# Neighbour sums: all twelve picked pairs of a span copied by ScalarE, none by VectorE

**Profile.** The page is one execution under the profiler, slowest core; times in us unless marked ns, Lnnn a source line. Parts: engine busy times, 40 slices in busy tenths (PEclk is TensorE's granted clock), DMA queues, the critical chain, the costliest instruction groups (busy, mean ns, idle before and its releaser), DMA issues. The chain is left out here.

```text
span 5379.8 us, 152230 instructions
## 1 busy us (share of the span) xinstructions
PE 4535.3 (84%) x46690; PEld 3163.4 (59%) x46690; DVE 4347.7 (81%) x13787; ACT 2381.3 (44%) x6306; POOL 3234.5 (60%) x3352
## 2 busy tenths in 40 slices
PE   4588888888888888749995999989899995799995
PEld 2355555555555555427774777764677773577773
DVE  6588888888888888779996888865788886788886
ACT  6344444444444444544442444436444444444442
POOL 0477777777777777550001777761677773677771
PEclk9666666666666666557776999999999997999996
DMA  5544444444444444453334444444444445544446
GB/s 160 148 124 125 125 125 126 126 125 126 125 125 125 125 125 125 109 157 92 91 91 136 134 136 137 132 105 136 141 137 132 138 137 141 161 138 138 132 138 168
DMA packets 547982, 701.69 MB, mean 130 GB/s; under 512 B 216594, under 2 KB 431171, under 8 KB 547708
## 3 DMA queue, kind: packets, MB, share of 16 engines
q0 software_dynamic: 151440, 361.73, 25.9%
q1 hardware_dynamic: 396444, 338.77, 21.2%
HBM read 632.68 MB, written 67.40 MB: 130 GB/s over the span
## 5 line engine op out<-in xcount | busy, mean ns | idle before, releaser
L742 POOL DMA_INDIRECT at_kv<-kv_tab,at_idx x1568 | 1532.4, 977 | 482.1 <-issue 474.8
L2106 POOL DMA_INDIRECT ag_spill<-g_tab,ag_idx x1008 | 977.7, 970 | 830.4 <-DMA ag_idx<-spill_tab 529.1
L2291 ACT ACTIVATE ag_msg<-ag_pair 128x768 bf16<-128x768 f32 x1152 | 871.8, 808 | 1236.9 <-PE ag_pair L2221 1214.1
L2230 PE MATMUL ag_sum<-ag_hot,ag_msg 128*128 128x224 bf16 x10368 | 1095.7, 260 | 0.0
L2230 PEld LDWEIGHTS ag_sum<-ag_hot,ag_msg 128*128 128x128 bf16 x10368 | 950.5, 98 | 184.5 <-issue 183.5
L2143 DVE TENSOR_SCALAR ag_hot<-iota_win,ag_node 128x224 bf16<-128x224 bf16 x4032 | 832.4, 290 | 0.0
L2221 PE MATMUL ag_pair<-xs,ag_pick 128*32 128x384 bf16 x13824 | 675.9, 331 | 63.9 <-DVE ag_pick L2133 63.9
L2112 POOL DMA_INDIRECT ag_spill<-g_tab,ag_idx x576 | 556.0, 965 | 175.5 <-issue 163.3
L2160 DVE CAST ag_msg<-ag_pair 128x768 bf16<-128x768 f32 x576 | 547.6, 951 | 98.6 <-PE ag_pair L2221 96.5
L2221 PEld LDWEIGHTS ag_pair<-xs,ag_pick 128*32 128x32 bf16 x13824 | 319.9, 97 | 283.3 <-issue 84.7
L2133 DVE TENSOR_SCALAR ag_pick<-ag_pick,iota_p 128x1024 bf16<-128x1024 bf16 x432 | 223.4, 517 | 238.0 <-DMA ag_pick<-slot_tab 238.0
(11 more groups left out here) (336 smaller groups left out, 8223.1 us busy)
## 6 DMA issues: line engine op xcount, KB each, us to landing
ag_pick<-slot_tab SPq DMA_DIRECT2D x144, 768.0 KB
rk_hi_bc<-hi_tab SPq DMA_DIRECT2D x48, 832.0 KB
ag_spill<-g_tab,ag_idx POOLq DMA_INDIRECT x1584
at_attr<-attr SPq DMA_DIRECT2D x196, 128.0 KB, 2.6
at_qd<-q_tab SPq DMA_DIRECT2D x1568, 12.0 KB
at_kv<-kv_tab,at_idx POOLq DMA_INDIRECT x1568, 2.8
tr_dv<-dinv_tab SPq DMA_DIRECT2D x72, 256.0 KB
g_tab<-xs SPq DMA_DIRECT2D x48, 384.0 KB, 2.7
```

The source lines that it names most:

```text
L742: nc.gpsimd.indirect_dma_start(kv[:, s.slot, ch, :], None, env["kv_tab"], bass.IndirectOffsetOnAxis(ap=idx[:, s.slot, ch:ch + 1], axis=0)) ...
L2106: nc.gpsimd.indirect_dma_start(spill[:, k, o, :], None, table, bass.IndirectOffsetOnAxis(ap=idx[:, k, o:o + 1], axis=0)).then_inc(tail_in[ ...
L2230: last = nc.tensor.matmul(sum_ps[k][:, 0:WIN], row[:, part * DIM:(part + 1) * DIM], hot[:, k, ch, :], start=first and part == 0, stop=end ...
L2291: nc.scalar.activation(msg[:, p % (2 * GROUP), :, :], pair_ps[p % 3][:, :, 0:3 * DIM], ACT.Copy).then_inc(copied[p], 1)
```

**Timings so far.**

| | before |
|---|---|
| median time (3 runs) | 5387.33 us (5383.9 to 5390.5) |
| profiled execution: its time / its span | 5381.56 us / 5379.8 us |
| PE busy | 4535.3 us (84%) |
| DVE busy | 4347.7 us (81%) |
| ACT busy | 2381.3 us (44%) |
| POOL busy | 3234.5 us (60%) |

**Computes.**

```python
def _gcn_conv(x, W, b, src, dst, norm, num_nodes):
    h = x @ W
    msg = h[src] * norm[:, None]
    out = jax.ops.segment_sum(msg, dst, num_segments=num_nodes)
    return out + b
...
h = _gcn_conv(x, W1, b1, src, dst, norm, n)
h = _batch_norm(jax.nn.relu(h), g1, beta1)
h = _gcn_conv(h, W2, b2, src, dst, norm, n)
h = _batch_norm(jax.nn.relu(h), g2, beta2)
h = _gcn_conv(h, W3, b3, src, dst, norm, n)
return _batch_norm(h, g3, beta3)
```

**Change tried.** Before, VectorE copied the pairs 1, 4, 7 and 10 of each span and ScalarE the other eight. Now ScalarE copies all twelve, in the order of the pairs, and the four copies are gone from VectorE's list. Nothing else differs.

```diff
-        BY_DVE = (1, 4, 7, 10)
+        BY_DVE = ()
...
-            steps(dve, sh.SPANS, 2, [(1, copy(1)), (0, take(0)), (0, tail_part), (0, hot_part(0)), (1, copy(4)), (0, take(1)),
-                                     (0, hot_part(1)), (2, merge), (1, copy(7)), (0, take(2)), (0, hot_part(2)),
-                                     (1, copy(10)), (0, hot_part(3))])
+            steps(dve, sh.SPANS, 2, [(0, take(0)), (0, tail_part), (0, hot_part(0)), (0, take(1)),
+                                     (0, hot_part(1)), (2, merge), (0, take(2)), (0, hot_part(2)),
+                                     (0, hot_part(3))])
```

**Outcome.** The edit hardly moved the run time (+0.43%).

The changed kernel takes 5412.27 us (median of 5 runs, 5410.35 to 5418.07) against 5387.66 us of the kernel before on the same chip (5383.9 to 5394.14): ratio 1.0043, 95% interval 1.0032 to 1.0054. It is slower by 24.6 us; the prediction was 5386 us, in a range that ended at 5398 us.

What follows compares the result with a forecast made beforehand. The prediction took TensorE (254.8 of 260 us busy) and GpSimd's gathers (260.3 us with gaps) to set the pace. The change summed to 0 us on the path, giving 5386 us, between 5366 and 5398 us.

Steps and rivals of the forecast that it cites:

- ScalarE has room for three copies per group: In a TensorE group of 2.92 us, ScalarE's three copies end 2.83 us after its start, so no backlog grows.
- GpSimd's gathers fill the steady stretch: In the 260 us steady stretch, GpSimd's gathers and the issue gaps between them add up to 260.3 us.
- the sum is 0 us on the path: Where the copies move from VectorE to ScalarE, the change adds and saves 0 us on the path.
- one-hots that VectorE makes sooner merely wait for a full engine: One-hot tiles that VectorE, freed of four copies per span, makes sooner wait for a full engine: 0 us gained.
- gathers might become shorter when VectorE does less: GpSimd's gathers shorten from 0.965 to 0.94 us, giving back 40 us, for 5347 us; faster by over 0.2%: chance 0.16.
- Taking work off an engine that isn't the bound costs nothing: VectorE, busy 221 of 260 us in the steady stretch, is no bound; losing four copies per span changes 0 us.

**Why the prediction was wrong.**

The main cause: GpSimd's indirect gathers, which set the pace of the neighbour sums together with TensorE, became 32.0 us longer in sum (1533.7 to 1565.7 us), because VectorE's one-hot instructions, which read and write SBUF, met them at worse moments once VectorE's four copies per span were gone. Most of it, 27 of the 32 us, lies in gathers that met a picking one-hot (`take`, 1024 elements, three per span). TensorE's wait for the gathered rows grew by 30.4 us, and the kernel by 24.6 us (5387.66 to 5412.27 us). With the picking one-hots cut into four shorter instructions and everything else as changed, the kernel took 5384.90 us, ratio 1.0006 to before (0.9996 to 1.0016), and the gathers 1540.6 us.

- **ScalarE has room for three copies per group: right.** The sum said that they end 2.83 us after a group's start; in the trace after it is 2.77 us, and the next group comes after 2.92 us. With ScalarE making four superfluous copies per span in the kernel before, 1728 in all as after the change, the time was 5384.99 us, ratio 1.0002 (0.9992 to 1.0011).
- **GpSimd's gathers fill the steady stretch: right.** They and their gaps make 260.3 of 260 us before and 260.4 after, with 205 gathers before and 202 after.
- **So the sum is 0 us on the path, and one-hots that VectorE makes sooner merely wait for a full engine: wrong, and this step decided the outcome.** It took the length of a gather as given, and the 32.0 us by which the gathers grew stood nowhere in the sum. The rows had the mean of a gather at 963 and 969 ns; the prediction asked whether gathers might become shorter when VectorE does less (5347 us), but not whether the same one-hots could hold them up for longer at other times. One gather that a picking one-hot of 0.47 us joined 0.08 us after its start lasted 1.43 instead of 0.95 us, and gathers of 1.2 us or more went from 5 to 77. On an engine whose work and gaps fill the stretch, most of such a stop is paid: copies of a constant from SBUF to SBUF, put into the changed kernel at the places of VectorE's former copies, made the gathers 141.5 us longer than before and the kernel 129.5 us slower.
- **Taking work off an engine that isn't the bound costs nothing: wrong in this case.** The four copies read PSUM and held no gather up (945 ns in the mean for the 61 gathers that began 0.05 to 0.15 us after one), but with them in the list the instructions that do met the gathers at harmless moments. Put back as copies that nobody needs, with ScalarE still making all twelve, they gave 5375.28 us, against 5382.21 us of the kernel before in that comparison, and gathers of 1535.9 us.

Why the copies keep the one-hots off the bad moments is only partly shown. Moving the second picking one-hot behind the next group of placing ones (`hot_part`), with no copies, left the time at 5410.05 us: the lengthened gathers moved from a span's end to the next span's start. With VectorE's copies out of PSUM in the list, the kernel before had 5 gathers of 1.2 us or more, and two variants with other timing, four superfluous copies on ScalarE or on VectorE, had 6 and 7; the changed kernel had 77. That the copies pace the one-hots in this way is read from these counts, and no run moved the one-hots alone back to their old moments.

The Trainium skill, "SBUF — State Buffer", section "Who interferes with whom", states that a VectorE instruction in a two-port fast mode contends with GpSimd for a shared port pair, and that one with at most one SBUF input outside these modes does not. The traces agree on the copies: with VectorE's four copies put back from PSUM, 953 ns each, the gathers took 1535.9 us in sum; with copies from SBUF to SBUF in the same places, 614 ns each, 1675.2 us. "VectorE: DVE Perf Modes" of the Trainium skill, section "What auto-detection actually checks", names as the conditions of one two-port mode a single source and a destination in SBUF, with outermost dimensions of more than one element that are both even or equal; a step of one is a condition of other modes. That fits the run in which the picking one-hots had a stride of two: they still held gathers up, and for longer (1674.9 us in sum). No run shows which mode an instruction ran in.

**What to carry to other kernels.**

When an engine fills its stretch with many short instructions, look at the spread of their lengths and not only at the mean: a few that are half as long again can point to a second engine that stops them. Before moving work off an engine with slack, ask what the rest of its list will then run beside. If GpSimd issues gathers all the time, keep VectorE's instructions on SBUF short (here 256 instead of 1024 elements), and leave it copies out of PSUM, which stopped nothing here.

**What was not expected of the hardware.**

- An indirect gather of GpSimd was stopped only at certain moments. One that began 0.08 us ahead of a picking one-hot lasted 0.48 us longer; in the trace after, the 17 picking one-hots that began 0.20 to 0.25 us after a gather's start left it at 949 ns in the mean, and the 34 that began 0.05 to 0.10 us after it at 1279 ns. The 50 gathers that began 0.05 to 0.15 us after a picking one-hot had begun lasted 1246 ns.
- It goes the other way too: in the trace before, the 120 picking one-hots that began 0.40 to 0.70 us after a gather's start lasted 616 ns in the mean, and the 116 that began 0.25 to 0.40 us after it 480 ns.
- A picking one-hot of 1024 elements costs 491 ns and one of 256 elements 302 ns in the mean (these overlap), so cutting it in four added 394.8 - 212.1 = 182.7 us of VectorE's time and still gave about 22 us back to the kernel: it was 24.6 us above the kernel before and then 2.7 us (5384.90 against 5382.21 us).
- A stride of two made the picking one-hot 830 ns long and the gathers 109.2 us longer in sum than in the changed kernel.
